# Value products of two pairs issued together at every second step, with three score banks and four work banks

## The edit

The items are given two names: `product` is now the value product on TensorE, and `pair` stays as the addition on GpSimd. In the odd steps of a unit the products of the step before and of this one stand one behind the other; the even steps have none. At the last step both stand between the row and the chunks. Bank 3 goes from the work banks to the score banks.

```diff
-        SCORE = (0, 1)
+        SCORE = (0, 1, 3)
         ACC = 2
-        WORK = (3, 4, 5, 6, 7)
+        WORK = (4, 5, 6, 7)
...
             elif p < PAIRS - 1:
                 first, second, rest = uses[0] if uses else [], uses[1] if len(uses) > 1 else [], \
                     [use for group in uses[2:] for use in group]
-                items = chunks[:1] + first + chunks[1:] + second + [("pair", g, 0)] + rest + late
+                products = [("product", g - 1, 0), ("product", g, 0)] if p % 2 else []
+                items = chunks[:1] + first + chunks[1:] + second + products + [("pair", g, 0)] + rest + late
             else:
                 items = [("row", U + 1, 0)] if U + 1 < NU else []
-                items += [("pair", g, 0), ("context", U, 0)] + chunks + everything
+                items += [("product", g - 1, 0), ("product", g, 0), ("pair", g, 0), ("context", U, 0)] + chunks + everything
                 items += [("query", U + 2, 0)] if U + 2 < NU else []
...
                         score_chunk(i)
-                    elif what == "pair":
+                    elif what == "product":
                         value_pair(i)
```

## What the kernel has to compute

```python
q_big = jnp.einsum('bshk,hkq->bshq', q_hk, w_kc_q)
kv_rope = kv_c * cos[None] + _rotate_half(kv_c) * sin[None]
q_r = jnp.einsum('bshq,hqr->bhsr', q_big, W_qr)
k_r = jnp.einsum('bld,hdr->bhlr', kv_rope, W_kr)
scores = jnp.einsum('bhsr,bhlr->bhsl', q_r, k_r)
attn = jax.nn.softmax(scores, axis=-1)
ctx_c = jnp.einsum('bhsl,bld->bhsd', attn, kv_rope)
```

## The kernel as it stood

| what | value |
|---|---|
| device time, three runs | 569.81, 604.76, 607.53 us (median 604.76) |
| profiled execution, slowest core | 570.6 us |
| spans of the 8 cores in it | 557.7 to 570.6 us |
| TensorE busy (PE) | 510.5 us, 89% |
| VectorE busy (DVE) | 344.2 us, 60% |
| ScalarE busy (ACT) | 238.3 us, 42% |
| GpSimd busy (POOL) | 266.1 us, 47% |
| chain that ended last, by engine | PE 66%, DVE 21%, ACT 6%, issue 4% |

### One profiled run, no edit

One profiled execution on the slowest core, in us unless ns is written; L12 is line 12 of the kernel. 1 busy time (PEld: TensorE's weight loads), 2 busy tenths in 40 slices (PEclk: granted clock), 3 DMA queues, 4 the chain that ended last, 5 costly groups with the idle time before them and its releaser, 6 DMA issues.

```text
span 570.6 us, 9594 instructions; the slowest of 8 cores (557.7 to 570.6 us)
## 1 busy us (share of the span) xinstructions
PE 510.5 (89%) x3590; PEld 337.8 (59%) x3590; DVE 344.2 (60%) x730; ACT 238.3 (42%) x647; POOL 266.1 (47%) x251
## 2 busy tenths in 40 slices
PE   4989898968999999569999999989999989999996
PEld 3865576746677776343555556645557545544585
DVE  1576766784445666854566666577664756677243
ACT  1623441244343655242455534445443545355300
POOL 8164321253923310205598875356564267677501
PEclk9999999975556999665799999999999989999999
DMA  7940000022112226200000000000000000000000
GB/s 206 283 120 0 2 1 1 2 64 66 32 38 61 66 65 198 90 1 0 2 1 1 2 1 1 2 7 2 1 1 0 2 9 0 1 2 1 2 1 16
DMA packets 13009, 19.24 MB, mean 34 GB/s; under 512 B 2367, under 2 KB 9232, under 8 KB 12834
## 3 DMA queue, kind: packets, MB, share of 16 engines
q1 hardware_dynamic: 12962, 18.62, 11.3%
HBM read 18.20 MB, written 0.41 MB: 33 GB/s over the span
## 4 chain that ended last, share of the span: by engine, by line
PE 66%; DVE 21%; ACT 6%; issue 4%; DMA 1%; POOL 1%; SPq 0%; POOLq 0%; DVEq 0%; ACTq 0%
PE psum L570 61%; DVE pmax L1353 9%; PE psum L653 3%; ACT probsT L916 1%; DMA a_bo<-in_L_attn_bo 1%; DVE drec L1368 1%; ACT hid L916 1%; PE psum L602 1%; DVE xf_tok L1127 1%; PE psum L743 1%; DVE attn L1127 1%; DVE kblock L1288 1%; DVE stat L1119 1%; ACT q_hl L916 1%; DVE q_hl L1345 1%
## 5 line engine op out<-in xcount | busy, mean ns | idle before, releaser
L916 ACT ACTIVATE prob_ring<-psum 120x400 f32<-120x400 f32 (+2 forms) x224 | 101.2, 468 | 124.8 <-PE psum L570 122.4
L1503 POOL TENSOR_TENSOR scores<-scores,prob_ring 120x800 f32<-120x800 f32 x63 | 118.3, 1877 | 33.3 <-ACT prob_ring L916 30.1
L1353 DVE TENSOR_REDUCE pmax<-psum 100x1 f32<-100x480 f32 (+1 forms) x192 | 113.4, 649 | 15.6 <-PE psum L570 15.1
L570 PE MATMUL psum<-prob_ring,ctx_tok 120*64 120x200 f32 (+1 forms) x768 | 91.0, 360 | 0.0
L570 PE MATMUL psum<-q_hl,hid 128*120 128x400 f16 (+1 forms) x192 | 73.4, 382 | 5.9 <-ACT prob_ring L916 4.7
L570 PEld LDWEIGHTS psum<-prob_ring,ctx_tok 120*64 120x64 f32 (+1 forms) x768 | 48.3, 141 | 29.8 <-issue 13.3
L1503 POOL TENSOR_TENSOR scores<-prob_ring 121x800 f32<-121x800 f32 x16 | 30.0, 1877 | 59.9 <-ACT prob_ring L916 59.9
L570 PEld LDWEIGHTS psum<-q_hl,hid 128*120 128x120 f16 (+1 forms) x192 | 26.2, 136 | 47.3 <-issue 29.5
L570 PE MATMUL psum<-prob_ring 64*96 64x64 f32 (+3 forms) x224 | 48.8, 351 | 4.6 <-ACT score_w L916 3.8
L570 PE MATMUL psum<-q_hm,kblock 65*121 65x400 f16 (+1 forms) x144 | 48.9, 339 | 0.0
L1426 POOL TENSOR_TENSOR kblock<-expq,rows_sb 128x400 f16<-128x400 f16 x32 | 26.5, 851 | 46.6 <-PE psum L570 36.7
(11 more groups left out here) (186 smaller groups left out, 930.9 us busy)
## 6 DMA issues: line engine op xcount, KB each, us to landing
prob_ring<-in_head_w SPq DMA_DIRECT2D x16, 288.0 KB, 2.8
f_W<-in_L_ffn_W SPq DMA_DIRECT2D x2, 1024.0 KB, 11.9
prob_ring<-in_head_w SPq DMA_DIRECT2D x16, 96.0 KB, 2.9
ctx_tok<-in_ctx SPq DMA_DIRECT2D x4, 360.0 KB
a_weights<-in_a_weights SPq DMA_DIRECT2D x1, 1024.0 KB
prob_ring<-in_head_w SPq DMA_DIRECT2D x16, 64.0 KB, 3.0
f_W<-in_L_ffn_w_gate SPq DMA_DIRECT2D x1, 1024.0 KB, 6.0
a_weights<-in_L_ffn_w_up SPq DMA_DIRECT2D x1, 1024.0 KB, 8.0
```

Of the source, the lines that this page charges most:

```text
L570: return nc.tensor.matmul(out, lhsT, rhs, start=start, stop=stop)
L916: return nc.scalar.activation(out, in_, func, **kw)
L1353: V.tensor_reduce(pmax[:, h, p:p + 1], w[0:T, 0:chunk_at((p + 1) * CPIECE) - chunk_at(p * CPIECE)], AX.X, ALU.max).then_inc(sem("work_free ...
L1503: G.tensor_tensor(psums[0:K, :, :], old[0:K, :, :], prob[g % 4][0:K, :, :], ALU.add)\
```

## Measured

Run time went up by 6.2%.

The changed kernel is slower: the ratio to the kernel before is 1.062, with a 95% interval of 1.045 to 1.079 (602.95 and 607.41 us against 569.81 us). The medians of all executions, 624.91 and 606.14 us, hold many in which some cores ran at a lower clock for a reason that both kernels share, and the comparisons leave those out.

A forecast was written before the change was run, and what follows sets the result against it. The prediction took a loop over three engines, not TensorE alone, to pace each unit. About 9 us over 12 waiting units gave 570 + 9 = 579, other units balancing; it took 578 us, range 563 to 589.

The forecast's parts named there:

- The loop of three engines: From row product to next row: paces each unit; the change moves 0.82 us, less about 0.1 us, into it.
- the forecast's sum: Last step of each unit: added product costs about 9 us in the 12 units that wait; 570 + 9 gives 579.
- The fourth work bank's loss: At the fourth maximum: adds a wait for the lowered queries, mostly hidden by VectorE's backlog; no size given.
- The two parts of the change were costed apart: Order: about 9 us over 12 waiting units; banks: a mostly hidden wait and little freed, no size given.
- The third score bank frees little: At the score banks: the added third bank frees little; no size given.
- The way to a faster kernel: TensorE itself the limit: 48 merged pairs save entry and exit, some 10 us, to 560 us; faster by over 2% 0.13.

## Review

### Why the forecast had the direction and missed the size

The forecast was 578 us, some 8 us slower; the kernel became some 35 us slower (569.81 us times 1.062 is 605 us). The main cause is the fifth work bank, taken away in an order that leaves TensorE no product for the wait that follows. Measured over 13 units, from the third to the last lowering of the queries (VectorE's `q_hl` subtractions, which leave the queries' low-order part; medians of eight cores), the kernel before takes 236.0 us. The new order alone makes it 249.4 us (+13.4); one work bank fewer on top 275.7 us (+26.3); the third score bank 269.7 us (-6.0).

A quiet unit, one with nothing else in it, shows waits and clock apart (the third of the 13, from lowering to lowering):

| what was changed against the kernel before | core, from and to | us | granted clock |
|---|---|---|---|
| nothing | 1, 310.27 to 324.95 | 14.68 | 1.00 |
| the order alone | 3, 296.20 to 312.05 | 15.85 | 1.00 |
| the banks alone | 1, 302.65 to 318.12 | 15.47 | 1.00 |
| order and banks | 3, 301.84 to 318.61 | 16.77 | 1.00 |
| order and banks | 1, 307.92 to 325.81 | 17.89 | 0.90 |
| order and one work bank fewer, two score banks | 5, 315.18 to 331.94 | 16.76 | 1.00 |
| order and one work bank fewer, two score banks | 1, 304.13 to 322.01 | 17.88 | 0.90 |

- **The loop of three engines** (row, queries, their copy and lowering, twelve maxima, next row), in which a second product between row and queries lengthens each unit by about 0.7 us: right. In the quiet unit, row to lowering grew from 4.72 us (319.86 to 324.58) to 5.40 us (320.04 to 325.44). Over 13 units these 0.68 us make 9 us, which is the forecast's sum. The order alone cost 13.4 us there: in the quiet unit VectorE also starved 0.46 us for strips, where it had not starved at all.
- **"The fourth work bank's loss adds a wait for the lowered queries at the fourth maximum, which VectorE's backlog mostly hides"**: the step that failed. The wait and its place were as forecast, 1.23 us each, but the missing bank is the largest cost, 26.3 us over the 13 units. With four banks TensorE can be no more than four unread items ahead of VectorE, and VectorE reads none until the queries are lowered. So the strips behind the wait come late and the backlog runs out: VectorE starves 1.02 us ahead of the last two maxima of the quiet unit where the clock holds, and 2.04 us where it falls. With the queries moved to columns outside the work banks, the fourth maximum no longer waited, and the denominators' sums behind it did, 1.40 us.
- **The two parts of the change were costed apart.** While the clock holds, that is nearly right: in the quiet unit the order alone costs 1.17 us, the banks alone 0.79 us, both together 2.09 us. Over the 13 units they cost 13.4 and 11.2 us, and together 33.7 us; the units in which the clock falls make most of the difference. The first product of a unit put back ahead of the maxima, with everything else as changed, recovered 11.7 us over the 13 units, and nothing in the quiet unit (16.76 against 16.77 us, both at clock 1.00).
- **The clock was not in the sum.** The granted clock fell towards 1.2 GHz in 6 of the 13 units on core 3 and in 10 on core 1, against 2 on either before the change, and a doubled product then took up to 2.94 us instead of 1.57 us. In the quiet unit that cost 1.12 us more. With useless products (four of ones, 1.09 us, ahead of the row and of the fourth maximum) put into the two idle places the clock was 0.98 to 1.00 and the 13 units took 257.3 us, 12.4 us less: over a third of the loss is the clock's. The Trainium skill ("TensorE: Matmul & The Clock Gate", Part 1: The HAM clock gate) says that the clock follows how busy the engine has lately been; by that rule the filling had to raise it, and the trace agrees with 0.91 against 1.00 on core 3. Another row does not agree, and the row decides: in the kernel before, the clock stood at 0.50 from 249 to 269 us on core 3, where the trace has TensorE busy throughout.
- **"The third score bank frees little"**: right in the quiet unit, where 16.76 us without it stand against 16.77 us. Over the 13 units it gave 6.0 us, as the clock fell in 6 of them with it and in 10 without (medians of the cores).
- **The way to a faster kernel** (each merged pair saves about 0.2 us): two products in a row hold TensorE 1.51 us (407.74 to 409.25) against 1.64 us for two single ones of 0.82 us. That is 0.13 us a pair, 6 us over 48 pairs, far less than the waits.

Why the clock falls in one unit and holds in another with the same waits stays open. The clock's share of the whole loss is an estimate too, since the filling takes some of TensorE's time itself.

### What to carry to other kernels

A buffer that a reader empties late is worth what the writer can do in the meantime: before a buffer is taken from a rotation, count how many unread items the writer lays down until the reader starts, and look which work stands behind the one that will then wait. A backlog hides a wait only while the writer catches up at its old speed. Waits of two changes may add up as costed (1.17 and 0.79 us apart, 2.09 us together), and the clock of an engine that they leave idle can come on top (1.12 us in the same unit).

### What the runs showed of the hardware

The same waits of about a microsecond went with a fall of TensorE's clock in some units and not in others. In a quiet unit of the changed kernel TensorE stood 1.12 us at the row and 1.22 to 1.23 us at the fourth maximum. On core 1 the clock was then 0.90 over the unit, and in a later unit of this core, with the same two waits, 0.61 and 0.53 in two windows before 1.00 returned; on the other seven cores the quiet unit ran at 1.00. With the new order and all five work banks, waits of 0.87 to 1.19 us at that place and 1.12 us at the row stood beside a clock of 0.97 to 0.98. With the two places filled by four products of ones each, it was 0.98 to 1.00: these products, 1.09 us at each place, gave no result and made the kernel 9 to 13 us faster (594.18 against 602.95 to 607.41 us). A gap in that stretch is not needed for a low clock either: in the kernel before, core 3 had 0.50 from 249 to 269 us with TensorE busy for all of these 20 us.
